# Another order of the prologue, two normalisations and the splits on GpSimd, and the FFN weight work in the steps of the first pair of heads

## The diff under test

- The loads are in another order: c and the first modulation weights come before x, the first block of x comes in halves, the query and key weights come before the second block of x, and the value weights and the second modulation weights come late.
- The second modulation is computed in step 9 of the first pair instead of in the prologue, and has its own buffer.
- The projections of the first unit run in the order q, k, k, q of the blocks, each between the preparations of the blocks; the transposes of the third block stand in step 0, those of the fourth in steps 1 and 2.
- For the blocks of the second batch GpSimd does the normalisation, the rounding copy and the split. For those of the first batch VectorE does the rounding copy, which was a second activation on ScalarE.
- GpSimd converts the FFN weights in pieces in steps 0 to 9 and does the rounding copy of the first six transposed banks. One exponential on one column stands at the start of ScalarE's list.

```diff
-        FFN_AT = dict(enumerate((4, 6, 7, 9, 11, 12, 14, 16, 22, 24)))
+        FFN_AT = dict(enumerate((6, 7, 8, 10, 11, 12, 14, 16, 22, 24)))
...
-        HT_AT = {2: 0, 3: 1}
+        FIRST = (0, 2, 3, 1)
+
+        XNT_AT = {0: (2, (0, 1)), 1: (3, (0,)), 2: (3, (1,))}
+        HT_AT = {1: (2, 0), 2: (2, 1), 3: (3, 0), 4: (3, 1)}
+
+        MOD_AT = 9
+        T_FIRST = 7
+        CONV_AT = {0: (0, 1), 1: (2,), 2: (3,), 3: (4,), 4: (5,), 5: (6, 7), 6: (8, 9), 7: (10,), 8: (11,), 9: (12,)}
...
             wmod_v = wmod_d.rearrange("(c p) n -> p c n", p=P)
-            load_x(0)
             with nc.allow_non_contiguous_dma(reason="a few hundred words, once"):
                 for c in range(DC):
                     sp.dma_start(cT[:, c, :], c_d[:, c * P:(c + 1) * P].rearrange("b p -> p b"))\
                       .then_inc(c_in, 16)
-            load_wmod(0, 2, wmod_in[0])
+            load_wmod(0)
+            load_x(0, 2)
+            load_x(0, 2, 2, x_in0b)
+            for w in range(2):
+                load_first(w, wqkv_in)
             load_x(1)
-            load_qkv(0)
-            load_wmod(3, 2, wmod_in[1])
             load_x(2)
             load_x(3)
+            load_first(2, wv_in)
+            load_wmod(1)
             for n, kind in enumerate((2, 5)):
                 sp.dma_start(wgate[:, n, :, :], wmod_v[:, :, kind * D:(kind + 1) * D]).then_inc(wmod_in[2], 16)
...
+            def normalise(n):
+
+                pool.wait_ge(rstd_done, n + 1)
+                if n == 2:
+
+                    pool.wait_ge(xnT_mm, n * DC)
+                for t in range(TB):
+                    tt = n * TB + t
+                    nc.gpsimd.tensor_scalar(xn_of(0, n)[:, t, :], x[:, tt, :], mv[:, tt, 0:1],
+                                            rstd[:, tt:tt + 1], ALU.add, ALU.mult).then_inc(xn_done, 1)
+
             rstd_block(0, 0)
+
+            pool.wait_ge(xn_done, TB)
+            split_wqk(0, 0)
             rstd_block(0, 1)
-            for a in range(2):
-                split_wqk(0, a)
-            rstd_block(0, 2)
-            rstd_block(0, 3)
+            pool.wait_ge(xn_done, 2 * TB)
+            split_wqk(0, 1)
+            for n in (2, 3):
+                rstd_block(0, n)
+                normalise(n)
             pool.wait_ge(ffnw_in, 11 * 16)
-            for s in range(GU):
-                nc.gpsimd.tensor_scalar(wgu_f[:, s, :], wgu_i[:, s, :], -ZERO_POINT, sgu[:, s:s + 1],
-                                        ALU.add, ALU.mult).then_inc(ffnw_f, 1)
-            for c in range(DC):
-                nc.gpsimd.tensor_scalar(wdraw[:, c, :], wd_i[:, c, :], -ZERO_POINT, sdn[:, c:c + 1],
-                                        ALU.add, ALU.mult).then_inc(ffnw_f, 1)
+
+            def convert(s):
+
+                if s < GU:
+                    nc.gpsimd.tensor_scalar(wgu_f[:, s, :], wgu_i[:, s, :], -ZERO_POINT, sgu[:, s:s + 1],
+                                            ALU.add, ALU.mult).then_inc(ffnw_f, 1)
+                else:
+                    c = s - GU
+                    nc.gpsimd.tensor_scalar(wdraw[:, c, :], wd_i[:, c, :], -ZERO_POINT, sdn[:, c:c + 1],
+                                            ALU.add, ALU.mult).then_inc(ffnw_f, 1)
+
+            def split_hT(n, c):
+
+                cols = slice(n * BANK, (n + 1) * BANK)
+                i = n * DC + c
+                pool.wait_ge(hT_raw, i + 1)
+                nc.gpsimd.tensor_copy(hTh[:, c, cols], htmp[0][:, i % 2, :]).then_inc(hT_hi, 1)
+                pool.wait_ge(hT_hi, i + 1)
+                nc.gpsimd.tensor_tensor(hTl[:, c, cols], htmp[0][:, i % 2, :], f32(hTh[:, c, cols]),
+                                        ALU.subtract).then_inc(hT_lo, 1)
             def pair(p, first, last):
                 for t in range(STEPS):
...
                         proj_split(p * (4 * UNITS) + 4 * ahead + g, ahead % 2, g)
+                    if first and t in HT_AT:
+                        split_hT(*HT_AT[t])
+                    if first and t in CONV_AT:
+                        for s in CONV_AT[t]:
+                            convert(s)
                     if first and FFN_OF.get(t - 1, FFN_Y) < FFN_Y:
                         k = FFN_OF[t - 1]
                         rows, cols, hi, lo = ffn_views(ffn_banks[k])
-                        pool.wait_ge(ffnw_hi, k + 1)
+                        pool.wait_ge(ffnw_read, k + 1)
+                        nc.gpsimd.tensor_copy(hi, ffnraw[0:rows, k % 2, 0:cols]).then_inc(ffnw_top, 1)
+                        pool.wait_ge(ffnw_top, k + 1)
                         nc.gpsimd.tensor_tensor(lo, ffnraw[0:rows, k % 2, 0:cols], f32(hi), ALU.subtract)\
                           .then_inc(ffnw_lo, 1)
                     if t == WO_AT:
...
+            nc.scalar.activation(exp_set[:, :], cT[:, 0, 0:1], ACT.Exp)
...
                 if i >= 2:
                     act.wait_ge(hT_lo, i - 1)
-                for dst in (htmp[m][:, i % 2, :], hTh[:, c, cols]):
-                    last = nc.scalar.activation(dst, xnT_bank(m, n, c), ACT.Identity,
-                                                bias=modc[:, 2 * m, c, b:b + 1],
-                                                scale=modc[:, 2 * m + 1, c, b:b + 1])
-                last.then_inc(hT_hi, 1)
...
-            for a in range(2):
-                split_wqk(0, a)
-            for n in range(2):
-                hT_blocks(0, n)
-            for g in range(4):
-                proj_out(g, 0, g, (proj, misc)[g % 2])
-            hT_blocks(0, 2)
+            split_wqk(0, 0)
+            hT_blocks(0, 0)
+            split_wqk(0, 1)
+            for n, g in enumerate(FIRST):
+                if n == 1:
+                    hT_blocks(0, 1)
+                proj_out(n, 0, g, (proj, misc)[n % 2], n % 2)
...
                 pe.wait_ge(wmod_in[m], 16)
                 if m:
-                    pe.wait_ge(mod_done, 1)
-                for n, kind in enumerate((3 * m, 3 * m + 1)):
+
+                    pe.wait_ge(wvo_lo, 1)
+                for n in range(2):
                     for c2 in range(DC):
                         at = (n * DC + c2) * B
                         for c in range(DC):
                             last = nc.tensor.matmul(misc[:, at:at + B],
-                                                    wmod[:, c, kind * D + c2 * P:kind * D + (c2 + 1) * P],
+                                                    wmod[m][:, c, n * D + c2 * P:n * D + (c2 + 1) * P],
                                                     siluc[:, c, :], start=c == 0, stop=c == DC - 1)
                 last.then_inc(mod_mm, 1)
...
             modulation(0)
             pe.wait_ge(const_done, 1)
             transpose_xn(0, 0)
-            transpose_xn(0, 1)
-            modulation(1)
-
+
+            pe.wait_ge(wqk_lo, 1)
+            for n, g in enumerate(FIRST):
+                if n == 1:
+                    transpose_xn(0, 1)
+                    pe.wait_ge(mod_done, 1)
+                for half in range(2):
+                    if n in (0, 2):
+
+                        pe.wait_ge(hT_lo, n + half + 1)
+                    run_proj(n, 0, g, half, (proj, misc)[n % 2], max(n - 1, 0))
             pe.wait_ge(wqk_lo, 2)
-            for g in range(4):
-                if g < 2:
-
-                    pe.wait_ge(hT_lo, (g + 1) * DC)
-                if g == 1:
-                    pe.wait_ge(mod_done, 2)
-                for half in range(2):
-                    run_proj(g, 0, g, half, (proj, misc)[g % 2], max(g - 1, 0))
-            run_proj(4, 1, 0, 0, read=3)
-            pe.wait_ge(proj_read, 4)
-            transpose_xn(0, 2)
+            for half in range(2):
+                run_proj(4, 1, 0, half, read=3)
...
                                 pe.wait_ge(wvo_lo, p * WVO + 3)
                             run_y(y_count(p, phase), m // YM, m % YM, 1 - phase)
-                    if first and t == 1:
-                        transpose_xn(0, 3, (0,))
-                    if first and t == 2:
-                        pe.wait_ge(hT_hi, 2 * DC + 1)
-                        transpose_xn(0, 3, (1,))
+                    if first and t in XNT_AT:
+                        n, chunks = XNT_AT[t]
+                        if n == 2:
+                            pe.wait_ge(proj_read, 4)
+                        elif 1 in chunks:
+                            pe.wait_ge(hT_raw, 2 * DC + 1)
+                        transpose_xn(0, n, chunks)
                     if first and t in GATE_AT:
                         gate_rows(GATE_AT.index(t))
                     if first and t in FFN_OF:
                         run_ffn_transposes(FFN_OF[t])
                     if qt == CSTEP + 1 and not (first and j == 0):
                         run_sums(p, j - 1, 1)
-                    if t == T_AT:
+                    if first and t == MOD_AT:
+                        modulation(1)
+                    if t == (T_FIRST if first else T_AT):
                         run_wvT(p, first)
```

(133 more changed lines are left out.)

## What the kernel has to compute

```python
mod = (silu(c) @ wmod).reshape(2, 6, 1, 256)
sa, ca, ga, sb, cb, gb = (mod[:, i] for i in range(6))
ga, gb = (sign(g) * maximum(abs(g), 0.25) for g in (ga, gb))
h = layernorm(x) * (1 + ca) + sa
q, k, v = split_heads(h @ w_qkv)
probs = softmax(q @ k.T / sqrt(128))
values = probs.sum(over queries)[:, None] * v     # einsum "bhqk,bhkd->bhkd"
x = x + ga * (merge_heads(values) @ w_o)
h = layernorm(x) * (1 + cb) + sb
W = lambda wq, s: (wq - 128.0) * s[:, None]
x = x + gb * ((silu(h @ W(gate).T) * (h @ W(up).T)) @ W(down).T)
```

## Where the time went without the edit

| | |
|---|---|
| time, median of 3 runs | 906.68 us (905.8 to 907.42) |
| the profiled execution: its time, its span | 906.47 us, 904.6 us |
| TensorE (PE) busy | 875.5 us (97%) |
| VectorE (DVE) busy | 769.9 us (85%) |
| ScalarE (ACT) busy | 690.3 us (76%) |
| GpSimd (POOL) busy | 542.2 us (60%) |
| HBM read and written | 14.30 and 2.10 MB |

### One profiled run, no edit

How to read it: one execution, slowest core, us unless ns; L and a number is a source line. 1 busy time by engine, 2 the same in 40 slices (tenths; PEclk the granted TensorE clock), 3 DMA queues, 4 the chain that set the end, 5 groups by cost and what they waited for, 6 DMA issues and landing times. The chain is left out here.

```text
span 904.6 us, 13984 instructions
## 1 busy us (share of the span) xinstructions
PE 875.5 (97%) x4138; PEld 720.0 (80%) x4138; DVE 769.9 (85%) x1025; ACT 690.3 (76%) x1661; POOL 542.2 (60%) x460
## 2 busy tenths in 40 slices
PE   5999999999999999999999999999999999979998
PEld 5778888888888888787888888888888777758887
DVE  5899898888888988888898889888988999988555
ACT  3788888888888888888888888888788788623332
POOL 2566765766576657575757575756676575842222
PEclk9999999999999999999999999999999999999999
DMA  9010001000100010000100010001000000000001
GB/s 290 7 54 6 1 0 36 13 1 1 35 12 0 1 34 13 0 0 1 46 0 0 1 46 0 0 2 46 0 0 0 1 1 1 1 1 7 21 21 47
DMA packets 18568, 16.99 MB, mean 19 GB/s; under 512 B 3536, under 2 KB 17744, under 8 KB 18512
## 3 DMA queue, kind: packets, MB, share of 16 engines
q1 hardware_dynamic: 18512, 16.40, 5.9%
HBM read 14.30 MB, written 2.10 MB: 18 GB/s over the span
## 5 line engine op out<-in xcount | busy, mean ns | idle before, releaser
L777 PE MATMUL score<-qk 128*128 128x512 f32 x1536 | 402.2, 397 | 5.2 <-POOL qk L403 2.8
L1097 DVE TENSOR_REDUCE nmax<-score 128x1 f32<-128x1024 f32 x256 | 311.6, 1217 | 81.4 <-PE score L777 78.6
L777 PEld LDWEIGHTS score<-qk 128*128 128x128 f32 x1536 | 280.0, 188 | 68.9 <-ACT prob L635 7.8
L635 ACT ACTIVATE prob<-score,nmax 128x1024 f32<-128x1024 f32 x256 | 283.8, 1109 | 44.6 <-DVE nmax L1097 44.0
L1108 DVE SCALAR_TENSOR_TENSOR psumw<-prob,rz,psumw 128x1024 f32<-128x1024 f32 x224 | 314.6, 1405 | 0.2
L403 POOL TENSOR_TENSOR qk<-praw,qk 128x512 fp32r<-128x512 f32 x124 | 195.4, 1576 | 190.5 <-ACT qk L536 190.5
L415 POOL TENSOR_TENSOR attn<-attn,ysc 128x256 f32<-128x256 f32 x248 | 242.8, 982 | 63.2 <-ACT ysc L563 53.4
L533 ACT ACTIVATE praw<-proj 128x512 f32<-128x512 f32 x126 | 75.6, 600 | 63.7 <-PE proj L746 61.9
L563 ACT ACTIVATE ysc<-ybank,colsum 128x256 f32<-128x256 f32 x242 | 100.5, 469 | 14.0 <-POOL attn L415 7.9
L792 PE MATMUL ybank<-mvoh,hTh 128*128 128x512 f32 x248 | 97.7, 394 | 4.8 <-DVE attn L1183 3.2
L746 PE MATMUL proj<-hTh,wqkh 128*128 128x512 f32 x252 | 99.5, 395 | 0.2 <-ACT praw L533 0.2
(11 more groups left out here) (167 smaller groups left out, 1081.3 us busy)
## 6 DMA issues: line engine op xcount, KB each, us to landing
wraw<-in_L_attn_w_qkv SPq DMA_DIRECT2D x24, 256.0 KB, 3.0
x<-in_L_attn_x SPq DMA_DIRECT2D x4, 512.0 KB, 7.1
woraw<-in_L_attn_w_o SPq DMA_DIRECT2D x8, 256.0 KB, 2.7
out<-attn SPq DMA_DIRECT2D x16, 128.0 KB, 1.7
prob<-in_L_wmod SPq DMA_DIRECT2D x2, 512.0 KB, 6.1
wdraw<-in_L_ffn_wq_down SPq DMA_DIRECT2D x1, 704.0 KB, 4.6
attn<-in_L_ffn_wq_gate SPq DMA_DIRECT2D x1, 640.0 KB, 8.7
attn<-in_L_ffn_wq_up SPq DMA_DIRECT2D x1, 640.0 KB, 6.0
```

What stands on the lines that cost most here:

```text
L635: nc.scalar.activation(prob[:, t % 4, :], score[t % 2][:, :, :], ACT.Exp, bias=nmax[:, t % 4:t % 4 + 1], scale=1.0, accum_out=zsum[:, t % ...
L777: last = nc.tensor.matmul(score[buf][:, h, :], st[:, tile], mov[:, h * BANK:(h + 1) * BANK], start=n == 0, stop=n == 2)
L1097: nc.vector.tensor_reduce(nmax[:, t % 4:t % 4 + 1], score[t % 2][:, :, :], AX.XY, ALU.max, negate=True).then_inc(max_done, 1)
```

## Expected

TensorE was taken to bound the kernel from the first attention step. Earlier scores -2.9 us, returned work +2.6 and regained idle time -2.1 summed to -2.4 us: 904.3 us, range 901.5 to 907.8.

## Measured

New time over old: 0.9978, so close to no change.

The changed kernel takes 904.11 us (median of 22 runs, 901.95 to 906.79), the kernel before 906.26 us (22 runs, 905.02 to 909.59). The ratio is 0.9978, with a 95% interval of 0.9969 to 0.9988: faster by 0.22%, or 2.15 us.

The account below looks back on a forecast made before the run.

Parts of the forecast that it names:

- TensorE sets the time from the first step on: Whole kernel: TensorE, 97% busy from the first attention step, leaves only some 14 us idle in prologue and first pair.
- The start of the scores would move by 2.9 us: Prologue: first scores start earlier, -3.4 modulation, -1.2 transposes, +1.0 later x, +0.7 half projection, to about 27.5 us.
- the microsecond for the later x: Prologue: loading x behind the modulation weights delays the start of the scores by 1 us.
- The work that comes back in the pair: First pair: modulation about 2.1 us, transposes 1.2, less 0.7 for the half projection, adds 2.6 us.
- 2.1 us of TensorE's idle time in the pair would vanish: First pair: of about 4 us idle, 2.1 us returns as VectorE and ScalarE lose work and a table load.
- the way to the slow side: First sixteen steps: full GpSimd delays projection splits and weight transposes, ending near 909 us; slower had chance 0.18.
- The tiles, copies and splits that GpSimd would get: GpSimd's added work: eight normalised tiles about 4.5 us, four blocks' copies and splits 8 us, six copies 4 us.

## Review

### Why the prediction was right, and where a step of it was not

The predicted 904.3 us and the measured 904.11 us lie close together, but the sum came out of steps that missed in opposite directions; that it fits so closely is luck.

**The main cause of the outcome.** The change lets the first attention step start 3.72 us earlier (at 26.71 us instead of 30.43), because the second modulation, 3.41 us of TensorE work in the chain to the first scores, is out of the prologue. With it alone put back there the first scores started at 30.97 us and the kernel took 911.37 us: nothing was left of the early start. Waits that fall away in the first steps, and some 0.8 us of transposes put off, make the lead 7.59 us by step 7. From there to step 24 it shrinks by 6.10 us. TensorE's gaps take 3.21 us of this: it waits 4.32 us for GpSimd, whose list is now full, where it waited 0.61 us before. Work takes the other 2.89 us, mainly the modulation and the transposes put off. In the trace 1.49 us are left at step 24, and the times say 2.15. With the ten rounding copies alone taken off GpSimd the kernel took 902.71 us, and TensorE no longer waited for GpSimd.

**TensorE sets the time from the first step on, so only the prologue and the first pair can gain: right.** In the loop both kernels run alike, TensorE is busy 99.7 of 100 us, and what an execution has gained by step 24 it keeps until the output and FFN part: the lead was 1.49 us at step 24 and 1.55 at 802 us.

**The start of the scores would move by 2.9 us: right in kind, too small by 0.8.** Of its terms the microsecond for the later x was mis-sized. The statistics of the first block start 2.06 us later (7.73 against 5.67), yet its transposes only 0.27 us later (12.51 against 12.24), because VectorE now takes the first block through before it begins the second block's statistics. A term was missing: TensorE reached its full pace earlier. Its projections went at 0.43 us from start to start until 24.8 us before, and only until about 19.9 us after; eleven slow projection matmuls became six. Two new waits for VectorE between the projections, 0.42 and 0.26 us, took part of that back. The Trainium skill, "TensorE: Matmul & The Clock Gate", section "Wait — 56ns, not 53.3ns?", gives 426.7 ns from start to start for 512 columns at 1.2 GHz, and 215.7 ns at 2.4 GHz. The slow pace here, 0.43 us, agrees with that; the fast one, 0.23 us, lies a little above it.

**The work that comes back in the pair would cost 2.6 us, 2.1 for the modulation and 1.2 for the transposes, less 0.7 for half a projection: right for the pieces, too large in sum.** The rows of the two measured 1.92 and 1.20 us (1.78 and 0.80 us from start to start). TensorE's busy time from step 0 to step 24 grew by 0.97 us only; why it is less than the sum of the pieces was not taken apart. A modulation costs 3.41 us in the slow prologue and 1.92 in step 9, so the move itself saves 1.5 us.

**2.1 us of TensorE's idle time in the pair would vanish: this step failed.** From step 0 to step 24 the gaps rose from 3.86 to 5.12 us. The old causes did vanish: from step 0 to step 7 the steps took 19.35 us instead of 23.22 and had no gap instead of 1.95 us, with no table load and no normalisation between a maximum and its exponential. But from step 7 on TensorE waited for GpSimd, 1.17 us for converted weights and 1.15 and 2.00 us for projection splits. That GpSimd would run full was named as the way to the slow side; it came true, and cost part of the gain rather than all of it. The tiles, copies and splits that GpSimd would get were put at 16.5 us; they measured 20.9. With the rounding copies alone (9.4 us of GpSimd's time in the pair) back on ScalarE the gaps from 40 to 80 us fell from 5.1 to 1.9 us.

**Why GpSimd's share mattered so much.** Steps 8 and 16 each begin a unit and need the split of the unit's last projection. In the changed kernel the split before step 16 ended at 78.59 us and the scores started at 78.64. With the modulation back in the prologue GpSimd began its list 3.64 us later, ended this split at 84.11 and the scores started at 84.17, behind a wait of 4.33 us in which the granted clock fell (0.66 from 80 to 90 us); that cost about 2.2 us more. With the copies on ScalarE the split ended at 73.81, and no wait was left. A full in-order list does not only delay the piece that was added to it: here it carried a late start to its last entry.

**What each part brought.** The normalisation of the second batch on GpSimd is worth its place: with it alone back on VectorE the kernel took 906.92 us, as slow as before, since 2.59 us of normalising then stood before the first maximum. The rounding copies on GpSimd are the part that cost, 1.4 to 1.9 us by the times (the intervals of the two ratios to the kernel before overlap at their ends) and about 1.8 us by the lead at step 24, once the 0.7 us by which x was there sooner in that execution are taken off.

**What stays open.** The times say 2.15 us and the trace 1.49 at step 24. Each lead comes from one traced execution, the single executions of the changed kernel lie 4.8 us apart, and the traced one is among the longest; what the others lead by was not traced. Two things are seen to differ between executions: when x is there (7.03 to 7.73 us with the same loads up to then), and the slow restart near the end, which in the traced one took about seven slow matmuls, or 1.3 us, more than in the profile of before. The order of the loads, the exponential at the start of ScalarE's list and the conversion in pieces were not tried alone.

### What to carry to other kernels

- Compare the start of the same step in both timelines, not only the ends: here a lead of 3.7 us grew to 7.6 and shrank to 1.5, and the waits at two of the steps where it shrank named the engine that was full.
- Before moving work to a less busy engine, add up its list between two deadlines, with the durations it has while the others work, and see what stands ahead of the entry that another engine waits for. A share of 60% over the span says nothing about a stretch in which it is 97%.
- Small setup work on TensorE can cost less inside the loop than in a prologue where TensorE runs slowly and everything waits for it: here 1.92 us against 3.41.

### What the runs showed of the hardware

- GpSimd's split of 128x512 values takes 1.27 to 2.28 us in the changed kernel (median 1.54). The one at 42.97 us took 1.28, beside VectorE's maximum over PSUM; the one at 49.48 took 2.28, 1.00 us longer, beside an accumulation on VectorE that reads two SBUF tensors (1.27 us, 49.37 to 50.64). The Trainium skill, "GPSIMD Engine Reference", section "Key points", says that GpSimd shares its SBUF interfaces with VectorE and contends with VectorE instructions that have two SBUF inputs. These two rows agree.
- The clock column reads 1.00 in both profiles from 10 to 30 us, although the matmuls there go at 0.43 us from start to start at first. Near the end the same pace stands beside 0.50 (804 to 808 us of the changed kernel). In these prologues the pace of the matmuls shows the slow stretch, and the column does not.
- After a wait of 3.21 us TensorE ran 14 matmuls at the slow pace in the profile of the changed kernel and about seven in that of the kernel before, with the same work ahead of the wait. With the copies back on ScalarE it ran about eight, and with the modulation back in the prologue six.
